# Slot scatters begun one step earlier, in parts of four, one, one and two, and the gap's exponential moved up in ScalarE's step

**Profiler page.** One profiled execution on the slowest core, in us unless ns is written; L12 is line 12 of the kernel. 1 busy time (PEld: TensorE's weight loads), 2 busy tenths in 40 slices (PEclk: granted clock), 3 DMA queues, 4 the chain that ended last, 5 costly groups with the idle time before them and its releaser, 6 DMA issues. The chain is left out here.

```text
span 1614.7 us, 40511 instructions
## 1 busy us (share of the span) xinstructions
PE 1459.3 (90%) x11029; PEld 1182.9 (73%) x11029; DVE 909.8 (56%) x4038; ACT 906.1 (56%) x3149; POOL 1015.6 (63%) x1661
## 2 busy tenths in 40 slices
PE   6999999999999999999999999999819999999950
PEld 4777778777777877777777877777617888888850
DVE  3666656575666757565666657566433444444436
ACT  5866766666666656666676666666402222324436
POOL 6856564656656565656656465655537777777744
PEclk9999999999999999999999999999858999999985
DMA  7100000000000000000000000000015655441235
GB/s 226 34 11 12 10 11 10 11 10 20 11 10 11 10 11 10 15 16 10 11 10 11 10 11 10 20 7 8 5 54 141 204 190 203 160 131 53 54 120 215
DMA packets 69797, 84.27 MB, mean 52 GB/s; under 512 B 29760, under 2 KB 55488, under 8 KB 66464
## 3 DMA queue, kind: packets, MB, share of 16 engines
q1 hardware_dynamic: 55392, 60.00, 12.0%
q0 software_dynamic: 13120, 18.72, 4.2%
q10 hardware_dynamic: 1152, 4.19, 0.6%
HBM read 38.42 MB, written 18.23 MB: 35 GB/s over the span
## 5 line engine op out<-in xcount | busy, mean ns | idle before, releaser
L396 POOL TENSOR_TENSOR p_sb<-p_sb,rinv 128x256 f32<-128x256 f32 (+1 forms) x1024 | 485.4, 505 | 392.8 <-DVE rinv L556 392.3
L597 DVE CUSTOM_DVE_ANT_0 psS<-psS,mask 128x256 f32<-128x256 f32 (+1 forms) x1024 | 336.3, 389 | 298.6 <-issue 238.4
L506 ACT ACTIVATE p_sb<-psS,nmax 128x256 f32<-128x256 f32 (+1 forms) x1024 | 421.7, 424 | 2.7 <-DVE nmax L597 2.6
L457 ACT ACTIVATE qk_sb<-psT 128x512 f32<-128x512 f32 x256 | 152.8, 597 | 275.2 <-PE psT L754 275.2
L563 DVE COPY pT_sb<-psPT 128x384 f32<-128x384 f32 x512 | 276.6, 545 | 22.6 <-PE psPT L777 22.6
L777 PE MATMUL psPT<-ident,p_sb 128*128 128x128 f32 x1536 | 237.5, 288 | 27.3 <-POOL p_sb L396 27.0
L766 PE MATMUL psS<-qk_sb 64*128 64x256 f32 (+1 forms) x2048 | 238.6, 351 | 5.6 <-ACT qk_sb L457 2.4
L766 PEld LDWEIGHTS psS<-qk_sb 64*128 64x128 f32 x2048 | 181.6, 187 | 79.1 <-ACT p_sb L506 35.4
L798 PE MATMUL psYZ<-pT_sb,v_sb 128*64 128x256 f32 (+1 forms) x2048 | 230.6, 347 | 0.5 <-ACT yT_sb L478 0.5
L506 ACT ACTIVATION_READ_ACCUMULATOR p_sb<-psS,nmax 128x1 f32 x1024 | 217.1, 212 | 0.0
L777 PEld LDWEIGHTS psPT<-ident,p_sb 128*128 128x128 f32 x1536 | 166.4, 143 | 68.4 <-POOL p_sb L396 30.3
(11 more groups left out here) (168 smaller groups left out, 2511.9 us busy)
## 6 DMA issues: line engine op xcount, KB each, us to landing
w_now<-f_up SPq DMA_DIRECT2D x25, 1024.0 KB
xT_raw<-in_xT SPq DMA_DIRECT2D x32, 128.0 KB, 2.1
x_res<-in_x SPq DMA_DIRECT2D x32, 128.0 KB, 2.2
w_raw<-in_w SPq DMA_DIRECT2D x16, 256.0 KB, 6.1
x<-x_cur SPq DMA_DIRECT2D x32, 128.0 KB, 1.9
x_all<-x SPq DMA_DIRECT2D x4, 1024.0 KB
ya<-y SPq DMA_DIRECT2D x8, 512.0 KB, 6.5
yb<-y SPq DMA_DIRECT2D x8, 512.0 KB, 6.4
```

The source lines that it names most:

```text
L396: last = nc.gpsimd.tensor_tensor(p[:, h, o:o + w], p[:, h, o:o + w], rinv[j][:, h, c:c + 1].to_broadcast([P, w]), ALU.mult)
L457: nc.scalar.activation(qk_sb[at.par(off)][:], T[:], ACT.Copy).then_inc(qk_ready, 1)
L506: nc.scalar.activation(p_sb[at.par(-1, PB)][:, h * PH + o:h * PH + o + w], S[j][:, h * BANK + o:h * BANK + o + w], ACT.Exp, bias=nmax[j][: ...
L597: nc.vector.tensor_tensor_reduce(out=s_ap, in0=s_ap, in1=mask[:, 2 * P - w:], scale=1.0, scalar=3.0e38, op0=ALU.add, op1=ALU.min, accum_ou ...
```

**Starting point.**

- time, median of 3 runs: 1615.36 us (1611.11 to 1616.34)
- the profiled execution: its own time, its span: 1616.45 us, 1614.7 us
- busy share of the span: PE, POOL, DVE, ACT: 90%, 63%, 56%, 56%
- slot scatters on POOL (L385): 128, 988 ns each by the page; back to back they start 1.26 to 1.35 us apart
- the slots of the trip near 1060 us are written (L672, DVE): 1066.68 us, 0.17 us long
- granted clock of PE in 512 to 516 us, 516 to 520 us, and the six stretches of 4 us before: 0.69, 0.88, and 1.00 in each
- PE transposes x1 (L826) in the trip shown below: at 1081.24 us, after PE's last matmul began at 1078.67 us
- expert phase begins: near 1200 us

**Task.**

```python
# x: 32 batches x 256 tokens x 128; 16 heads of 64; 8 experts, hidden 512, top 2
def attn(x, Q, K, V, W):
    q, k, v = (einsum(...) for each head)            # per head and token
    att = where(causal, q @ k.T / d_query, -inf)
    p = softmax(att)
    return einsum('dvh,bhcv->bcd', W, p @ v) * ...

def ffn(x, Wg, W1, W3, W2):
    probs = softmax(x @ Wg)                           # 8 experts
    top_w, top_idx = top_k(probs, 2); top_w /= top_w.sum()
    combine = one_hot(top_idx) weighted by top_w
    hidden = silu(x @ W1[e]) * (x @ W3[e])            # for every expert e
    return combine-weighted sum of hidden @ W2[e]

x = layernorm(x + attn(x, Q, K, V, W))
x = layernorm(x + ffn(x, Wg, W1, W3, W2))
```

**Modification.** It moves the first slot scatters from step 13 of the trip to step 12, where the slots are written, and shares the eight out as 4, 1, 1 and 2 over steps 12 to 15, each lot behind the scaling of that step. On ScalarE the exponential of the gap, with its two waits, moves in step 11 from behind the projection's copy to right behind the first head's exponentials, ahead of the copies of y and of the values.

```diff
--- before.py
+++ after.py
@@ -45,10 +45,10 @@
     GROUPS = 2 * (C // P) * 2
     H, HD = wz.shape[:2]
     NP = H // 2
-    CHOOSE, ASSIGN, SCATTER = NP + 1, NP + 4, NP + 5
+    CHOOSE, ASSIGN, SCATTER = NP + 1, NP + 4, NP + 4
     VC = 4
     V_AT = {2: 0, 3: 1, 5: 2, 6: 3}
-    SCATTERS = [(0, 3), (3, 6), (6, 8)]
+    SCATTERS = [(0, 4), (4, 5), (5, 6), (6, 8)]
     PB = 4
     TC = C // P
     TRIPS = NB // 2
@@ -510,6 +510,10 @@
         def step(at):
             if at.has(-1):
                 exps(at, 0)
+            if at.has_route(CHOOSE + 2):
+                act.wait_ge(gap_ready, at.trip() + 1)
+                wait(act, entry_ready, at.trip())
+                nc.scalar.activation(egap[:], gap[:], ACT.Exp).then_inc(egap_ready, 1)
             if at.has(-5):
                 y_copy(at, -5)
             aux_copy(at)
@@ -517,10 +521,6 @@
                 exps(at, 1)
             if at.has(1):
                 qk_copy(at, 1)
-            if at.has_route(CHOOSE + 2):
-                act.wait_ge(gap_ready, at.trip() + 1)
-                wait(act, entry_ready, at.trip())
-                nc.scalar.activation(egap[:], gap[:], ACT.Exp).then_inc(egap_ready, 1)
             if at.hp == NP - 1 and at.has_batch(2):
                 xt_high(at.batch(2), at.bpar(2), (at.i + (at.kb + 2) // 2) * 16 + 16)
             if at.first:
```

**Outcome.** The edit saved 2.7% of the run time.

The changed kernel takes 1571.3 us, median of four runs (1568.3 to 1575.6), beside 1615.68 us before: a ratio of 0.9734, 95% interval 0.9712 to 0.9755. It is 44 us faster. The profiled execution has a span of 1571.8 us, 42.9 us less than before.

What follows compares the result with a forecast made beforehand. In the attention phase PE waits long only behind scatter bursts in POOL's queue. Saving 4.5 - 1.1 = 3.4 us for fifteen bursts gives 51 us, less a fifth 41: 1574 us, range 1558 to 1596.

Steps and rivals of the forecast that it cites:

- What a burst cost: POOL's eight scatters lengthen a batch from 33.81 to 38.66 us: 4.85 us, 2.3 us PE waits, the rest lowered clock.
- That at most 0.3 us would be left: Early scatters bring later scalings about 2.8 us earlier; at most 0.3 us of PE's wait remains, saving 4.5 us per burst.
- The moved exponential: ACT waits for the gap, moving copies of y and values by 1.8 us; PE's projection waits 1.1 us more per trip.
- The sum and the fifth taken off: 4.5 - 1.1 = 3.4 us for fifteen steady bursts, 51 us; a fifth off for waits that come up between, leaving 41.
- That one scatter, not three, stands ahead of x1: After four early scatters POOL issues one, one and two; x1 is ready near 1078, ahead of PE at 1079.5.
- The way to the other side: New wait before the value copy lowers PE's clock every trip, four scatters delay the next scaling: 1630 us; slower, chance 0.07.

**Why the prediction was right, and where a size was off.**

The prediction gave 1574 us, 1558 to 1596; the kernel takes 1571.3 us, 44 us less than before.

**The main cause.** POOL issues the eight slot scatters of a trip (a burst) in the same queue in which it scales p, the softmax weights, and normalises x1, the sum behind the attention, for TensorE. Each takes about 1.28 us there. Before the change, they began one step after the slots were known, three, three and two at a time, and pushed back x1 and three scalings, so that TensorE's batch took 38.03 us on average where a batch without scatters takes 33.81 us. After, four of them run while TensorE does the head mix and POOL has nothing else to do, and the batch takes 34.20 us. With the scatters moved alone and the exponential left in its place the kernel took 1561.7 us (0.9673 of before, interval 0.9654 to 0.9691): the whole gain is the scatters', and more than the whole.

**What a burst cost: mechanism right, size too large.** The prediction took 4.85 us per burst, from the two batches of one trip, and said that 2.3 us of it were TensorE's waits for POOL and the rest was clock. The burst that it measured is the last of the steady part, where the loop ends, and it is not like the others: one scatter came 1.33 us late in it, TensorE waited 1.70 us for x1 and 4.35 us in all, and the granted clock stayed at 1.00. In the thirteen bursts before it TensorE waited 2.2 to 2.5 us, the clock fell behind the waits each time (in the burst looked at to 0.69 and 0.88 in 8 us), worth 1.7 us, and the burst cost 4.06 to 4.46 us; the mean over all fourteen is 4.22 us. So waits and clock are the right two parts for the bursts inside the loop, but the price came from the one burst that has no clock part. With the waits on POOL gone the clock is 1.00 over the whole steady part: the clock's part was a second gain from the same cause. The Trainium skill, "TensorE: Matmul & The Clock Gate", Part 1, says that activity releases the throttle; that agrees with the side of it seen here, full clock while TensorE is kept busy.

**That at most 0.3 us would be left: nearly.** 0.39 us was left on average, from nearly nothing to 1.75 us. The prediction looked for it in POOL's queue, where it counted every later scaling 2.8 us earlier; in a burst inside the loop they come 2.0, 4.6 and 4.6 us earlier. What is left is elsewhere: TensorE's waits for POOL are down to 0.4 us in all, and of the 5.5 us left over in fourteen bursts 3.7 us lie in one step, whose length goes with how late VectorE takes its first maximum in a new trip of the loop.

**The moved exponential: right, a little too dear.** The prediction read that ScalarE would stand until the gap is written, and that the copy of the values behind it would hold TensorE's projection: 1.1 us per trip. It is 0.93 us: ScalarE waited 1.56 us for the gap, and behind it the copy of the values started 0.26 us after that of y, where 0.40 us lay between them before. (The profile shows 0.66 us of it as idle time of TensorE.) With the exponential moved alone the kernel took 1629.27 us (1.0104 of before, interval 1.0087 to 1.0121). So the change holds one good part and one bad part, and the time of the whole hides the second.

**The sum and the fifth taken off.** 4.5 - 1.1 = 3.4 us a trip was foretold and 2.90 us came. The prediction took fifteen such bursts; fourteen lie wholly in the steady part, and the fifteenth runs on into the stretch where the pipeline drains. The fifth that it deducted without a named cause stood in for these sizes. That the prediction landed so near, at 41 us of gain against 44, is in part luck: no wait that it named is worth that fifth.

**That one scatter, not three, stands ahead of x1** was counted through in the prediction, and matters. With the same early start but lots of three, three and two, the kernel took 1590.39 us: the wait for x1 returned, 8.4 us in the steady part, and 19 of the 44 us were lost.

**The way to the other side** was that the new wait would bring the clock down in every trip and that four scatters would delay the next scaling. Neither happened: the clock is 1.00 behind the 0.66 us wait, and the scaling came 0.55 us late, without TensorE waiting for it.

**What to carry to other kernels.**

When an engine's side work stands in the queue ahead of what the busiest engine needs, look for the stretch in which that engine waits for a long job of the busiest one, and count the side work into it item by item; what does not fit goes one at a time behind deadlines that have slack, and last ahead of the tightest one (here the normalisation). Before moving an instruction with a wait forward on an in-order engine, compare the time of its producer with the time at which the engine would reach it: here 1.6 us lay between, and copies that free accumulator banks stood behind it. Take a cost that is to be multiplied by trips from a trip in the middle of the loop, and not from its last one.

**What the runs showed of the hardware beyond that.**

VectorE (DVE) comes late where the loop branches back. At each of the thirteen such edges of the changed kernel its first maximum of the new trip started 1.04 to 3.22 us after the scores were done (2.2 to 4.4 us after its own last instruction). In the middle of every trip, on the way into the loop and on the way out of it 0.14 us lay between; in the kernel before it was 1.04 to 2.59 us at the same thirteen edges. What it cost TensorE: in the changed kernel a gap of 2.2 us behind DVE's last instruction went with a step 1 (the second of the batch) of 3.71 us, as long as in a batch without a burst, a gap of 3.1 us with 4.1 us, and one of 4.37 us with 5.40 us. Before the change TensorE waited for POOL at that place, and no wait for VectorE showed there. The Trainium skill, "Runtime: NRT & Kernel Launch", Instruction fetch mechanics, says that a taken branch to code that is no longer held has to fetch it by DMA first. The trace has a packet or two in an instruction queue around each of the thirteen edges and none around the way out of the loop, which fits, but such packets occur elsewhere too, and no run took the branch away: the cause of the gap stays open.

The granted clock did not go by the length of the waits. With the exponential alone moved, nine of the fourteen bursts had 2.0 to 3.6 us of TensorE's waits and lost 1.7 us of clock each; the other five had 3.0 us of waits, in five pieces, and the clock stayed at 1.00. In the kernel with the scatters moved alone one wait of 1.71 us was followed by a granted clock of 0.71 in a stretch of 4 us, and that batch took 37.21 us; one of 1.43 us in the changed kernel was not followed by a fall. What decides it, these runs do not show.

In the last trip of the loop one scatter came late without a releaser in the profile, 1.33 us before the change and 2.08 us after it, where the others of its lot follow each other after 0.30 us. This was not tried.
